# The turning of the ternary weights and the tile pipeline of the last layer in one block

## Chip, cores and metric

One Trainium2 (trn2) chip, one core. The metric is the device time of one execution of the whole program in microseconds, the median of several runs. The program has four layers; the change is in the last one, the ternary feed-forward.

## The reference

```python
# x is (32, 64, 256) float32, so 2048 tokens of 256
x = x + _L0_xattn_ref(_layernorm(x), ctx_1024, ...)
x = x + _L0_ffn_ref(_layernorm(x), ...)
x = x + _L1_xattn_ref(_layernorm(x), ctx_1024, ...)
x = x + _L1_ffn_ref(_layernorm(x), W_fc, W_proj)      # the layer of the change

def _L1_ffn_ref(x, W_fc, W_proj):                     # DIM 256, HIDDEN 1024
    w1 = _ternary_weight(W_fc, 64)                    # groups of 64: -scale, 0 or +scale
    h = jnp.square(jax.nn.relu(jnp.einsum('bsd,hd->bsh', x, w1)))
    hn = _rms_norm(h)
    w2 = _ternary_weight(W_proj, 64)
    return jnp.einsum('bsh,dh->bsd', hn, w2)
```

## The kernel before

The last layer, `ffn_ternary`, works on 16 tiles of 128 tokens. Its ternary weights were rounded during an earlier layer and lie in SBUF in the layout of the inputs; a first block turns them: 8 groups of four TensorE transposes into four PSUM banks, which ScalarE (even groups) and VectorE (odd groups) copy to `w1` and `w2`. A second block is a software pipeline over the tiles: load, layer norm (VectorE and GpSimd), transpose of x, the product with `w1`, rectify and square, transpose of h, the product with `w2`, residual and store. `pipeline(eng, total, per, [(lag, stage), ...], lead)` runs in each step every stage on the tile that entered `lag` steps ago; the first `lead * per` steps and the last ones are straight code, the rest is a loop. Two semaphore clears with barriers separate the layers, and a block ends with a meeting of all engines. The turning uses the same PSUM banks (`h_ps`, `ht_ps`) as the pipeline.

Of the kernel before, what the change touches and what calls it, by code (L numbers as in the profile page):

```python
# [16 lines left out]
P = 128  # L17
TOKENS = 2048
DIM = 256
# [1909 lines left out]
def ffn_ternary(nc, x_in, x_out, ternary, w1, w2, ident, minus_half):  # L1929
# [5 lines left out]
    HIDDEN = 1024  # L1935
# [4 lines left out]
    W = NH * DIM  # L1940

    with ExitStack() as stack:
# [5 lines left out]
        def sem(name):  # L1948
            return layer_semaphore(nc, stack, held, "f_" + name)

        def bank(name, shape):
# [12 lines left out]
        turned_made = sem("turned_made")  # L1964
        turned_out = [sem(f"turned_out{i}") for i in range(2)]
        banks = [h_ps[0], h_ps[1], ht_ps[0], ht_ps[1]]
        TURNS = 2 * W // BANK

        turns = [(0, [(a, k) for a in range(g * 4, g * 4 + 4)], w1[:, k, g * BANK:(g + 1) * BANK])
                 for k in range(DK) for g in range(NH // 4)]  # L1970
        turns += [(1, [(a, c) for c in (2 * g, 2 * g + 1) for a in range(DK)],
                   w2[:, 2 * g:2 * g + 2, :].rearrange("p c d -> p (c d)")) for g in range(NH // 2)]

        with nc.Block() as block:
            @block.tensor
            def _(pe):
                for n, (i, blocks, _) in enumerate(turns):
                    if n >= 4:
                        pe.wait_ge(turned_out[n % 2], n // 2 - 1)
                    cols = (DIM, HIDDEN)[i]  # L1980
                    for at, (a, b) in enumerate(blocks):
                        first = i * W + a * cols + b * P
                        mm = pe.transpose(banks[n % 4][:, at * P:(at + 1) * P], ternary[:, first:first + P],
                                          ident[:])
                    mm.then_inc(turned_made, 1)

            @block.scalar
            def _(act):
                for n, (_, _, dst) in enumerate(turns):
                    if n % 2 == 0:  # L1990
                        act.wait_ge(turned_made, n + 1)
                        act.copy(dst, banks[n % 4][:]).then_inc(turned_out[0], 1)

            @block.vector
            def _(dve):
                for n, (_, _, dst) in enumerate(turns):
                    if n % 2 == 1:
                        dve.wait_ge(turned_made, n + 1)
                        dve.tensor_copy(dst, banks[n % 4][:]).then_inc(turned_out[1], 1)


        xt = sb("xt", [P, 2, DIM])
        xres = sb("xres", [P, 2, DIM])
        stats = sb("stats", [P, 6])
# [20 lines left out]
        with nc.Block() as block:  # L2025
# [17 lines left out]

            @block.tensor
            def _(pe):
                def hidden(u):
                    pe.wait_ge(xnt_lo, u.n + 1)
                    for i in range(NB):
                        wait(pe, relu_made, (u.n - 1) * NB + i + 1)
                        for a in range(2):  # L2050
                            for k in range(DK):
                                mm = pe.matmul(h_ps[i][:], xnt[:, u.m, a, k, :], w1[:, k, i * BANK:(i + 1) * BANK],  # L2052
                                               start=(a + k == 0), stop=(a == 1 and k == DK - 1))
                        mm.then_inc(h_made, 1)

                def turn_h(u):
                    pe.wait_ge(square_made, u.n + 1)
                    for i in range(NB):
                        wait(pe, ht_lo, (u.n - 1) * NB + i + 1)
                        for b in range(BANK // P):  # L2060
                            c = i * (BANK // P) + b
                            mm = pe.transpose(ht_ps[i][:, b * P:(b + 1) * P], h[:, u.m, c * P:(c + 1) * P], ident[:])  # L2062
                        mm.then_inc(ht_made, 1)

                def output(u):
                    wait(pe, res_made, u.n - 1)
                    for c in range(NH):
                        if c % (BANK // P) == 0:
                            pe.wait_ge(ht_lo, u.n * NB + c // (BANK // P) + 1)
                        for a in range(2):  # L2070
                            mm = pe.matmul(o_ps[u.m][:], ht[:, u.m, a, c, :], w2[:, c, :],  # L2071
                                           start=(a + c == 0), stop=(a == 1 and c == NH - 1))
                    mm.then_inc(o_made, 1)

                def turn_x(u):
                    pe.wait_ge(xn_made, u.n + 1)
                    wait(pe, xnt_lo, u.n)
                    for k in range(DK):
                        mm = pe.transpose(xt_ps[:, k, :], xn[:, u.m, k * P:(k + 1) * P], ident[:])
                    mm.then_inc(xnt_made, 1)  # L2080

                pipeline(pe, TILES, 2, [(2, hidden), (1, turn_x), (4, output), (3, turn_h)], 3)

            @block.scalar
            def _(act):
                def rectify(u):
                    wait(act, square_made, u.n)
                    for i in range(NB):
                        act.wait_ge(h_made, u.n * NB + i + 1)
                        act.activation(relu[:, i * BANK:(i + 1) * BANK], h_ps[i][:], ACT.Relu).then_inc(relu_made, 1)  # L2090

                def sum_squares(u):
                    act.wait_ge(square_made, u.n + 1)
                    wait(act, msq_made, u.n - 1)
                    wait(act, ssq_made, u.n)
                    act.activation(spare[:], h[:, u.m, :], ACT.Square, accum_out=ssq[:, u.m:u.m + 1]).then_inc(ssq_made, 1)

                def h_high(u):
                    wait(act, o_made, u.n - 1)
                    for i in range(NB):  # L2100
                        act.wait_ge(ht_made, u.n * NB + i + 1)
                        act.copy(ht[:, u.m, 0, 4 * i:4 * i + 4, :].rearrange("p c n -> p (c n)"), ht_ps[i][:]).then_inc(ht_hi, 1)  # L2102

                def x_high(u):
                    act.wait_ge(xnt_made, u.n + 1)
                    wait(act, h_made, (u.n - 1) * NB)
                    act.copy(xnt[:, u.m, 0], xt_ps[:]).then_inc(xnt_hi, 1)

                pipeline(act, TILES, 2, [(2, rectify), (1, x_high), (3, sum_squares), (3, h_high)], 3)

            @block.vector
            def _(dve):
                def h_low(u):
                    for i in range(NB):
                        dve.wait_ge(ht_hi, u.n * NB + i + 1)  # L2115
                        dve.tensor_tensor(ht[:, u.m, 1, 4 * i:4 * i + 4, :].rearrange("p c n -> p (c n)"), ht_ps[i][:],  # L2116
                                          f32(ht[:, u.m, 0, 4 * i:4 * i + 4, :]).rearrange("p c n -> p (c n)"),
                                          ALU.subtract).then_inc(ht_lo, 1)

                def layer_norm(u):  # L2120
                    dve.wait_ge(x_in_t[u.m], 16 * (u.j + 1))
                    dve.bn_stats(stats[:], xt[:, u.m, :]).then_inc(stats_made, 1)  # L2122
                    wait(dve, xn_made, u.n)
                    dve.wait_ge(stats_made, u.n + 1)
                    stand(dve, passed)
                    dve.bn_aggr(meanvar[:], stats[:]).then_inc(meanvar_made, 1)  # L2126

                def layer_norm_apply(u):
                    dve.wait_ge(rstd_made, u.n + 1)
                    wait(dve, xnt_made, u.n - 1)  # L2130
                    dve.tensor_scalar(xn[:, u.m, :], xt[:, u.m, :], meanvar[:, 0:1], rstd[:], ALU.subtract,  # L2131
                                      ALU.mult).then_inc(xn_made, 1)

                def x_low(u):
                    dve.wait_ge(xnt_hi, u.n + 1)
                    dve.tensor_tensor(xnt[:, u.m, 1], xt_ps[:], f32(xnt[:, u.m, 0]), ALU.subtract).then_inc(xnt_lo, 1)

                def add_residual(u):
                    dve.wait_ge(o_made, u.n + 1)
                    dve.wait_ge(rnorm_made, u.n + 1)  # L2140
                    dve.wait_ge(xres_in[u.m], 16 * (u.j + 1))  # L2141
                    dve.scalar_tensor_tensor(out=xres[:, u.m, :], in0=o_ps[u.m][:], scalar=rnorm[:, u.m:u.m + 1],  # L2142
                                             in1=xres[:, u.m, :], op0=ALU.mult, op1=ALU.add).then_inc(res_made, 1)

                pipeline(dve, TILES, 2, [(0, layer_norm), (1, x_low), (0, layer_norm_apply), (4, add_residual),
                                         (3, h_low)], 3)

# [129 lines left out]
```

## Time and profile before

| | |
|---|---|
| time before, median of 3 runs | 964.11 us (961.06 to 964.38) |
| time of the profiled execution | 957.16 us |
| span of the profiled execution | 955.5 us |
| TensorE matmuls busy (all layers) | 797.4 us, 83% |
| VectorE busy | 655.0 us, 69% |
| mean granted TensorE clock | 0.926 of full speed |
| ternary layer in the trace | from 847.99 us to the end at 955.5 us |

The busy shares are of the whole program. The change touches only the last layer, so the times that matter are read from its stretch of the trace; 1 us is 0.10% of the whole.

### The profile page before, as it was taken

Reading aid. Unit: us, or ns where it says so; the run is one execution under the profiler, and the core shown is the slowest. Engines: PE = TensorE matmul, PEld = TensorE weight load, DVE = VectorE, ACT = ScalarE, POOL = GpSimd, SP = SyncE. Lnnn points to the kernel's source line nnn. Section 1 sums busy time; section 2 is a strip of 40 time slices with the busy share of each in tenths; the row PEclk is TensorE's granted clock in tenths of the full one; section 3 lists DMA queues with packets and bytes.
Section 4 is the critical chain, followed back from the end, with each engine's and each line's share of the span. In section 5 each row is a group of like instructions: output and inputs, shape, how many; then the busy total and the mean of one; then the engine's idle time right before and its main releaser. Section 6 shows DMA issues by size and latency. Waiting matters only on the chain. (4 is left out here: it accounts for less than half of the span.)

```text
span 955.5 us, 21138 instructions
## 1 busy us (share of the span) xinstructions
PE 797.4 (83%) x5992; PEld 667.0 (70%) x5992; DVE 655.0 (69%) x1561; ACT 489.3 (51%) x1088; POOL 547.5 (57%) x838
## 2 busy tenths in 40 slices
PE   1588998856728999369999999999999999748997
PEld 1456776646617888358888888888888888646886
DVE  4488888826435778347777777777777787516784
ACT  2367777621115555225555655655655655415664
POOL 6478989822663887245555555555555554205663
PEclk9989999965568999769999999999999999988999
DMA  3724334449224333210111111111011111001221
GB/s 110 190 80 170 143 137 155 160 153 353 78 99 172 105 103 105 72 31 12 38 43 43 41 42 41 36 41 39 25 30 36 41 42 40 7 17 51 77 70 56
DMA packets 67041, 78.41 MB, mean 82 GB/s; under 512 B 15130, under 2 KB 59422, under 8 KB 66210
## 3 DMA queue, kind: packets, MB, share of 16 engines
q1 hardware_dynamic: 59282, 51.44, 17.1%
q10 hardware_dynamic: 4624, 17.83, 4.7%
q0 software_dynamic: 3072, 8.39, 2.8%
q8 instruction: 29, 0.48, 0.2%
q14 instruction: 34, 0.28, 0.1%
HBM read 42.11 MB, written 35.52 MB: 81 GB/s over the span
## 5 line engine op out<-in xcount | busy, mean ns | idle before, releaser
L1878 POOL TENSOR_TENSOR w_rnorm<-w_ssq,minus_half 128x4 f32<-128x4 f32 x128 | 128.7, 1017 | 18.1 <-DVE w_ssq L1782 17.2
L1871 POOL TENSOR_TENSOR w_pn<-w_probs,w_rsums 128x256 f32<-128x256 f32 x64 | 39.3, 615 | 130.9 <-DVE w_rsums L1790 130.9
L1646 PE MATMUL w_q_ps<-w_weights,w_xnt 128*128 128x512 f32 x384 | 109.9, 423 | 4.6 <-DVE w_qn L1798 3.6
L1701 PE MATMUL w_o_ps<-w_weights,e_weights 128*128 128x256 f32 x768 | 108.0, 291 | 1.4 <-DVE e_weights L1806 1.4
L1782 DVE TENSOR_REDUCE w_ssq<-w_squares 128x4 f32<-128x516 f32 x128 | 84.6, 687 | 22.7 <-ACT w_squares L1729 20.8
L1701 PEld LDWEIGHTS w_o_ps<-w_weights,e_weights 128*128 128x128 f32 x768 | 96.6, 192 | 1.7 <-DVE e_weights L1806 1.7
L1750 ACT CAST e_weights<-w_y_ps 128x512 fp32r<-128x512 f32 x64 | 37.7, 589 | 96.5 <-PE w_y_ps L1690 96.5
L1646 PEld LDWEIGHTS w_q_ps<-w_weights,w_xnt 128*128 128x128 f32 x384 | 69.2, 193 | 25.3 <-DVE w_qn L1798 4.6
L1798 DVE TENSOR_TENSOR w_qn<-w_q_ps,w_rnorm 128x512 f32<-128x512 f32 x64 | 44.2, 691 | 54.2 <-POOL w_rnorm L1878 46.9
L679 POOL TENSOR_TENSOR n_kb<-n_kt,n_mask 128x512 f32<-128x512 f32 x64 | 64.8, 1042 | 2.8 <-ACT n_kt L516 2.8
L1729 ACT ACTIVATE w_squares<-w_q_ps 128x512 f32<-128x512 f32 x64 | 38.4, 600 | 49.0 <-PE w_q_ps L1646 49.0
L1653 PE MATMUL w_k_ps<-w_weights,w_cts 128*128 128x512 f32 x192 | 56.9, 406 | 0.0
L1806 DVE TENSOR_TENSOR e_weights<-w_y_ps,e_weights 128x512 fp32r<-128x512 f32 x64 | 43.7, 683 | 17.7 <-ACT e_weights L1750 16.5
L1016 PE MATMUL e_wide_ps<-e_weights,e_xbt 128*128 x234 | 49.9, 350 | 3.1 <-issue 1.5
L670 POOL TENSOR_TENSOR n_pn<-n_probs,n_rsums 128x768 f32<-128x768 f32 (+1 forms) x32 | 38.8, 1233 | 21.9 <-DVE n_rsums L621 21.9
L1690 PE MATMUL w_y_ps<-w_pt,w_cdup 64*128 64x128 f32 x512 | 46.3, 300 | 0.1
L1798 DVE TENSOR_TENSOR w_kn<-w_k_ps,w_rnorm 128x512 f32<-128x512 f32 x64 | 44.3, 692 | 1.6 <-POOL w_rnorm L1878 1.6
L1016 PEld LDWEIGHTS e_wide_ps<-e_weights,e_xbt 128*128 128x128 f32 x234 | 38.4, 195 | 9.4 <-issue 8.7
L1740 ACT ACTIVATE w_qt<-w_turn_ps,w_gains 128x512 f32<-128x512 f32 x64 | 44.0, 688 | 0.3 <-PE w_turn_ps L1671 0.3
L1634 PE MATMUL w_s_ps<-w_kt,w_qt 128*64 128x64 f32 x1024 | 43.9, 228 | 0.0
L1653 PEld LDWEIGHTS w_k_ps<-w_weights,w_cts 128*128 128x128 f32 x192 | 37.2, 194 | 9.2
L1634 PEld LDWEIGHTS w_s_ps<-w_kt,w_qt 128*64 128x64 f32 x1024 | 35.0, 137 | 10.6 <-issue 10.5
(246 smaller groups left out, 2100.7 us busy)
## 6 DMA issues: line engine op xcount, KB each, us to landing
rows_scratch<-n_zeros ACTq DMA_DIRECT2D x17, 1024.0 KB, 4.4
e_xb<-rows_scratch SPq DMA_DIRECT2D x39, 128.0 KB, 2.0
rows_scratch<-e_yb SPq DMA_DIRECT2D x39, 128.0 KB, 1.7
n_xt<-in_x_dram SPq DMA_DIRECT2D x16, 128.0 KB, 2.7
n_xres<-in_x_dram SPq DMA_DIRECT2D x16, 128.0 KB, 2.1
x_scratch<-n_xres SPq DMA_DIRECT2D x16, 128.0 KB, 1.7
ternary<-x_scratch SPq DMA_DIRECT2D x4, 512.0 KB, 6.5
w_weights_raw<-in_w_wo_dram SPq DMA_DIRECT2D x1, 2048.0 KB, 13.6
```

What stands on the lines that cost most here:

```text
L679: pool.tensor_tensor(kb[:, u.m % 2, c, b], kt[:, c, None, b * SEQ:(b + 1) * SEQ].to_broadcast([P, HC, SEQ]), mask[:, :, None].to_broadcast ...
L1016: mm = pe.matmul(wide_ps[s % 2][:, 0:GU], xbt[:, s % 2, a, k, :], w1[:, b, bass.ds(expert_of[s], 1), k * GU:(k + 1) * GU].rearrange("p e n ...
L1634: mm = pe.matmul(s_ps[half, h, :], qt[:, u.m % 2, h, half], kt[:, u.m % 2, h, half], start=True, stop=True)
L1646: mm = pe.matmul(q_ps[:], xnt[:, a, k, :], wq[:, b, k, cols], start=(a + b + k == 0), stop=(b == 1 and k == DK - 1))
L1653: mm = pe.matmul(k_ps[:], cts[:, s, a, :], wk[:, b, cols], start=(a + b == 0), stop=(b == 1))
L1690: mm = pe.matmul(y_ps[:, par, 0:PAIRS, b * SEQ:(b + 1) * SEQ], cdup[rows, s, b, :], pt[rows, :, b * SEQ:(b + 1) * SEQ], start=True, stop=True)
L1701: mm = pe.matmul(o_ps[:, 0:DIM], y[:, a, h, :], w.product(b, q * QUAD + h), start=(q + h + a + b == 0), stop=(q == NQ - 1 and h == QUAD - ...
L1740: act.activation(qt[:, u.m % 2], turn_ps[:], ACT.Copy, scale=gains[:, 2:3]).then_inc(qt_out, 1)
L1782: dve.tensor_reduce(ssq[:, i, :], squares[:, i], X, ALU.add).then_inc(ssq_made, 1)
L1798: dve.tensor_tensor(out[:, u.m % 2, :].rearrange("p (h d) -> p h d", h=QUAD), ps[:].rearrange("p (h d) -> p h d", h=QUAD), rnorm[:, i, :, ...
L1806: dve.tensor_tensor(y_by_bank(1), y_ps[:, :, 0:PAIRS, :], f32(y_by_bank(0)), ALU.subtract).then_inc(y_lo, 1)
L1878: pool.tensor_tensor(rnorm[:, i, :], ssq[:, i, :], minus_half[:].to_broadcast([P, QUAD]), ALU.pow).then_inc(rnorm_made, 1)
```

## The change

The separate block of the turning is gone. Its three instruction streams stand now at the head of the pipeline block: TensorE's transposes first, then a wait until both copying engines are done, then its pipeline; ScalarE's copies ahead of its pipeline; VectorE's copies, all of them, ahead of its pipeline. SyncE (loads and stores) and GpSimd had no part in the turning, so nothing stands ahead of their pipelines. The instructions and their sizes are the same; one end of a block falls away.

```diff
--- before.py
+++ after.py
@@ -1971,34 +1971,6 @@
         turns += [(1, [(a, c) for c in (2 * g, 2 * g + 1) for a in range(DK)],
                    w2[:, 2 * g:2 * g + 2, :].rearrange("p c d -> p (c d)")) for g in range(NH // 2)]
 
-        with nc.Block() as block:
-            @block.tensor
-            def _(pe):
-                for n, (i, blocks, _) in enumerate(turns):
-                    if n >= 4:
-                        pe.wait_ge(turned_out[n % 2], n // 2 - 1)
-                    cols = (DIM, HIDDEN)[i]
-                    for at, (a, b) in enumerate(blocks):
-                        first = i * W + a * cols + b * P
-                        mm = pe.transpose(banks[n % 4][:, at * P:(at + 1) * P], ternary[:, first:first + P],
-                                          ident[:])
-                    mm.then_inc(turned_made, 1)
-
-            @block.scalar
-            def _(act):
-                for n, (_, _, dst) in enumerate(turns):
-                    if n % 2 == 0:
-                        act.wait_ge(turned_made, n + 1)
-                        act.copy(dst, banks[n % 4][:]).then_inc(turned_out[0], 1)
-
-            @block.vector
-            def _(dve):
-                for n, (_, _, dst) in enumerate(turns):
-                    if n % 2 == 1:
-                        dve.wait_ge(turned_made, n + 1)
-                        dve.tensor_copy(dst, banks[n % 4][:]).then_inc(turned_out[1], 1)
-
-
         xt = sb("xt", [P, 2, DIM])
         xres = sb("xres", [P, 2, DIM])
         stats = sb("stats", [P, 6])
@@ -2043,6 +2015,16 @@
 
             @block.tensor
             def _(pe):
+                for n, (i, blocks, _) in enumerate(turns):
+                    if n >= 4:
+                        pe.wait_ge(turned_out[n % 2], n // 2 - 1)
+                    cols = (DIM, HIDDEN)[i]
+                    for at, (a, b) in enumerate(blocks):
+                        first = i * W + a * cols + b * P
+                        mm = pe.transpose(banks[n % 4][:, at * P:(at + 1) * P], ternary[:, first:first + P],
+                                          ident[:])
+                    mm.then_inc(turned_made, 1)
+
                 def hidden(u):
                     pe.wait_ge(xnt_lo, u.n + 1)
                     for i in range(NB):
@@ -2079,10 +2061,20 @@
                         mm = pe.transpose(xt_ps[:, k, :], xn[:, u.m, k * P:(k + 1) * P], ident[:])
                     mm.then_inc(xnt_made, 1)
 
+                def turn_first():
+                    pe.wait_ge(turned_out[0], TURNS // 2)
+                    pe.wait_ge(turned_out[1], TURNS // 2)
+
+                turn_first()
                 pipeline(pe, TILES, 2, [(2, hidden), (1, turn_x), (4, output), (3, turn_h)], 3)
 
             @block.scalar
             def _(act):
+                for n, (_, _, dst) in enumerate(turns):
+                    if n % 2 == 0:
+                        act.wait_ge(turned_made, n + 1)
+                        act.copy(dst, banks[n % 4][:]).then_inc(turned_out[0], 1)
+
                 def rectify(u):
                     wait(act, square_made, u.n)
                     for i in range(NB):
@@ -2142,6 +2134,13 @@
                     dve.scalar_tensor_tensor(out=xres[:, u.m, :], in0=o_ps[u.m][:], scalar=rnorm[:, u.m:u.m + 1],
                                              in1=xres[:, u.m, :], op0=ALU.mult, op1=ALU.add).then_inc(res_made, 1)
 
+                def turned_low(first, end):
+                    for n, (_, _, dst) in enumerate(turns):
+                        if n % 2 == 1 and first <= n < end:
+                            dve.wait_ge(turned_made, n + 1)
+                            dve.tensor_copy(dst, banks[n % 4][:]).then_inc(turned_out[1], 1)
+
+                turned_low(0, TURNS)
                 pipeline(dve, TILES, 2, [(0, layer_norm), (1, x_low), (0, layer_norm_apply), (4, add_residual),
                                          (3, h_low)], 3)
```

## Rows read from the trace of the kernel before

**Rows 1.** Timeline, from the turning to the first product: start, us, engine, line, operation.

```profile
847.99 1.57 PEld L1983 LDWEIGHTS f_h_ps<-ident,ternary 128*128 128x128 f32 x8 [4.00 <-issue]
...
853.39 0.69 DVE L1999 CAST e_weights<-f_ht_ps 128x512 fp32r<-128x512 f32 x1 [0.18 <-PE f_ht_ps L1983]
854.35 8.77 SPq L2030 DMA_DIRECT2D f_xt<-x_scratch  x4
858.30 0.43 DVE L2122 BATCH_NORM_STATS2 f_stats<-f_xt 128x6 f32<-128x256 f32 x1 [4.22 <-DMA f_xt<-x_scratch]
...
862.24 3.40 PE L2052 MATMUL f_h_ps<-e_weights,f_xnt 128*128 128x512 f32 x8 [0.92 <-DVE f_xnt L2136]
```

**Rows 2.** Windows of 2 us: busy by engine (PE, PEld, DVE, ACT, POOL), PE clock, DMA.

```profile
848.00:850.00 2.00, 1.98 (x10) 2.00 (x11) 0.01 (x1) 0.59 (x1) 0.00 (x0) 0.50 0.00 0
...
862.00:864.00 2.00, 1.76 (x4) 1.47 (x5) 1.12 (x4) 0.00 (x0) 0.62 (x3) 0.50 0.08 20
```

**Rows 3.** Chain that ended last, its longest pieces in the last tiles: start, us, piece.

```profile
939.88 1.86 PE f_h_ps L2052 x8
```

## Prediction

> Where the change acts, no engine is the limit. The turning starts at 847.99 us and ends with VectorE's last copy at 854.08 (853.39 + 0.69). Only then is the load of the first tile issued, at 854.35, and VectorE idles 4.22 us until its statistics start at 858.30 [rows 1]. What stands there is a wait on one load behind the end of the block.
>
> The change moves that load beside the turning. Issued near 848 it needs about 3.95 us (854.35 to 858.30) and lands near 852, two microseconds before VectorE is through with its copies [rows 1]. VectorE's order keeps all copies ahead of the layer norm, so the layer norm doesn't overlap the turning; it starts right behind the last copy, near 854.1. The sum is 858.30 - 854.08, less a small gap: 4.2 us off the path. GpSimd's part of the layer norm, the transposes of x and the first product keep their lengths and move up together. The turning itself, the loop and the drain stay as they are, and nothing in them waits for what the change moves.
>
> The clock adds a second term of uncertain sign. The first product ran at a granted clock of 0.50 [rows 2] and took 3.40 us [rows 1], against 1.86 us for the same eight matmuls late in the layer [rows 3]. TensorE's idle stretch shrinks from about 7 to about 3 us. If the clock then stays up, up to 1.5 us more is gained; I take it as unlikely, since the turning itself, behind 4.00 us of idle [rows 1], ran at 0.50 too [rows 2], and count nothing.
>
> The strongest way to the other side: the longer straight code, or the shifted start, disturbs the fill of the pipeline or the loop, and a tenth of a microsecond more per tile with some cost of fetching the code eats the gain and leaves about 969 us.
>
> I predict 959.9 us, from 957.0 to 962.6. Faster by over 0.5%: 0.33; within 0.5%: 0.61; slower by over 0.5%: 0.06.

## Result and profile after

Ten runs of each kernel were made. The changed kernel took 954.58 us in the median (951.52 to 960.91), the kernel before 962.35 us (957.45 to 965.24); the ratio is 0.9946 with a 95% interval of 0.9924 to 0.9968, so 5.2 us less, with 3.1 to 7.3 us as bounds. The two medians alone lie 7.8 us apart (0.9919), outside these bounds, and why the ratio gives less isn't shown. To the median of 26 other runs of the kernel before, 960.43 us, the distance is 5.9 us. The two profiled executions hide the gain: their spans are 955.6 us after and 955.5 us before. What the change did is read from the last layer alone.

The page of after, its span and busy times:

```profile
span 955.6 us, 21128 instructions
PE 804.1 (84%) x5992; PEld 674.2 (71%) x5992; DVE 656.8 (69%) x1561; ACT 488.8 (51%) x1088; POOL 545.1 (57%) x838
```

The timeline of after from the end of the layer before to the first product, which answers to [rows 1]:

```profile
849.43 0.33 SPq L1607 DMA_DIRECT2D x_scratch<-w_xres  x1
852.71 16.26 SPq L2002 DMA_DIRECT2D f_xt<-x_scratch  x5
...
852.76 1.94 PE L2024 MATMUL f_h_ps<-ident,ternary 128*128 128x128 f32 x8 [3.82 <-PEq L74]
...
857.97 0.69 DVE L2141 CAST e_weights<-f_ht_ps 128x512 fp32r<-128x512 f32 x1 [0.18 <-PE f_ht_ps L2024]
858.58 0.42 DVE L2114 BATCH_NORM_STATS2 f_stats<-f_xt 128x6 f32<-128x256 f32 x1
...
860.99 0.41 PE L2061 MATMUL f_xt_ps<-ident,f_xn 128*128 128x128 f32 x2 [3.06 <-DVE f_xn L2123]
...
862.32 3.54 PE L2034 MATMUL f_h_ps<-e_weights,f_xnt 128*128 128x512 f32 x8 [0.92 <-DVE f_xnt L2128]
```

The load is issued with the first transposes (852.71), and the statistics (858.58) follow the last copy without a wait; the 4.22 us behind `<-DMA f_xt` [rows 1] are gone. VectorE's list of waits between 846 and 870 us (us in total, times, longest) had the load as its second entry before:

```profile
DVE f_stats L2122 <- DMA f_xt<-x_scratch: 4.2, 1, 4.2
```

The list of after has no DMA in it. The 3.5 us behind ScalarE stood there before too, as 3.7 us:

```profile
DVE e_weights L2141 <- PE f_h_ps L2024: 5.5, 2, 5.3
DVE f_xnt L2128 <- ACT f_xnt L2099: 3.5, 2, 3.1
DVE w_xres L1855 <- PE w_o_ps L1701: 3.0, 1, 3.0
DVE f_xn L2123 <- POOL f_rstd L2169: 1.5, 2, 1.1
DVE e_weights L2141 <- PE f_ht_ps L2024: 1.0, 2, 0.8
```

The window of 2 us that answers to [rows 2] (busy of PE, PEld, DVE, ACT, POOL, then the granted clock, DMA share, GB/s) and the piece of the chain that answers to [rows 3]:

```profile
862.00:864.00 2.00, 1.68 (x5) 1.35 (x6) 1.20 (x4) 0.00 (x0) 0.71 (x2) 0.66 0.16 47
```

```profile
940.07 1.85 PE f_h_ps L2034 x8
```

The first product still runs mostly at the lower level of the clock (3.54 us, 3.40 before), and late in the layer the same eight matmuls take the same time. Finer windows show where the clock changes. Before, it was at its lower level (0.50) as the product began and came back near its end:

```profile
862.00:862.50 0.50, 0.26 (x1) 0.26 (x2) 0.34 (x2) 0.00 (x0) 0.31 (x1) 0.50 0.11 35
865.00:865.50 0.50, 0.50 (x4) 0.37 (x3) 0.00 (x0) 0.00 (x0) 0.00 (x0) 0.94 0.00 0
```

After, it was still at full speed as the product began and fell some 0.3 us later:

```profile
862.00:862.50 0.50, 0.18 (x1) 0.18 (x2) 0.27 (x1) 0.00 (x0) 0.50 (x1) 1.00 0.65 189
862.50:863.00 0.50, 0.50 (x2) 0.45 (x3) 0.39 (x2) 0.00 (x0) 0.07 (x1) 0.64 0.00 0
```

The layer in three parts, from the first transpose of the turning to the end of the span (all kernels of this study; worked out from the starts in their timelines and the spans, which are printed to 0.1 us, so the last two columns are good to about 0.05 us):

| kernel | turning's start to first statistics | to first product | to the end | layer |
|---|---|---|---|---|
| before | 10.28 | 3.94 | 93.26 | 107.48 |
| after | 5.82 | 3.74 | 93.28 | 102.84 |
| two blocks, loads in the first | 6.28 | 3.69 | 93.49 | 103.46 |
| one block, loads wait for the turning | 8.29 | 4.01 | 93.49 | 105.79 |
| one block, statistics ahead of the last copy | 4.89 | 3.75 | 94.05 | 102.69 |
| two blocks, loads held back by about 3 us | 11.15 | 3.94 | 93.61 | 108.70 |

The layer became 4.64 us shorter, 4.46 of it before the first statistics. Everything ahead of the layer is the same code, yet the turning starts 4.74 us later in the trace of after (852.76 against 848.02), which makes the two spans look equal. 3.31 of these 4.74 us are there when the layer before begins its loads (400.65 us after, 397.34 before).

One more difference lies in the DMA traffic. In the trace of before, a packet of the instruction queue stands among the packets of the first loads. The transfers between 855 and 858 us, before:

```profile
DMA packets 286, 0.28 MB, mean 92 GB/s; under 512 B 31, under 2 KB 285, under 8 KB 285
q1 hardware_dynamic: 285, 0.26, 29.1%
q8 instruction: 1, 0.02, 3.4%
f_xt<-x_scratch SPq DMA_DIRECT2D x1, 128.0 KB, 3.9
```

and between 856.6 and 858.3 us of the same trace, a strip of GB/s in 40 slices:

```profile
GB/s 0 0 0 0 0 0 0 0 24 0 0 24 0 24 0 24 0 0 24 0 0 24 0 24 0 24 0 24 24 24 24 24 24 24 24 0 0 0 0 0
DMA packets 18, 0.02 MB, mean 10 GB/s; under 512 B 2, under 2 KB 18, under 8 KB 18
```

The first two loads have 288 packets, 18 for each of 16 engines if they are spread evenly. One large packet of the instruction queue, a code packet, took 3.4% of 16 engines over 3 us, which is 1.6 us of one engine. It begins at 855.3 us, as the load's own packets do. Between 855.3 and 856.6 us these lines stand for the same trace:

```profile
q1 hardware_dynamic: 270, 0.25, 61.4%
q8 instruction: 1, 0.02, 7.9%
```

270 packets are 15 engines' shares of 18. Then no packet begins until 856.9 us, when the code packet ends (855.3 + 1.6), and from there exactly 18 packets come in one by one until 858.1 us. In the trace of after the same loads have the DMA engines for themselves, from 852.7 to 856.7 us:

```profile
DMA packets 288, 0.26 MB, mean 66 GB/s; under 512 B 32, under 2 KB 288, under 8 KB 288
q1 hardware_dynamic: 288, 0.26, 23.2%
f_xt<-x_scratch SPq DMA_DIRECT2D x2, 128.0 KB, 2.1
```

They land after 2.1 us and not after 3.9. Here the code packet begins at 868.4 us.

The Trainium skill, "DMA: Bandwidth & Descriptors", section "Queues, rings and completion order", says that each DMA engine takes turns between the queues that have work for it and drains a whole packet of one before it goes on. The trace of before agrees as far as it goes: the packets that it shows late are as many as one engine's share, behind a packet of 16 KB that took 1.6 us.

### The profile page after: what moved, and what is told of

Its sections match the earlier page's. It is cut to its first block and busy times, and to the rows that moved or that the text cites. A ratio compares the mean times of both kernels' runs of the same rounds, so it can differ in the third digit from the quotient of the medians.

```text
span 955.6 us, 21128 instructions
## 1 busy us (share of the span) xinstructions
PE 804.1 (84%) x5992; PEld 674.2 (71%) x5992; DVE 656.8 (69%) x1561; ACT 488.8 (51%) x1088; POOL 545.1 (57%) x838
## 5 line engine op out<-in xcount | busy, mean ns | idle before, releaser
L1646 PE MATMUL w_q_ps<-w_weights,w_xnt 128*128 128x512 f32 x384 | 108.8, 419 | 5.9 <-DVE w_qn L1798 4.9
L1701 PE MATMUL w_o_ps<-w_weights,e_weights 128*128 128x256 f32 x768 | 110.0, 294 | 1.4 <-DVE e_weights L1806 1.4
```

The lines of the kernel that those rows point to most:

```text
L1646: mm = pe.matmul(q_ps[:], xnt[:, a, k, :], wq[:, b, k, cols], start=(a + b + k == 0), stop=(b == 1 and k == DK - 1))
L1701: mm = pe.matmul(o_ps[:, 0:DIM], y[:, a, h, :], w.product(b, q * QUAD + h), start=(q + h + a + b == 0), stop=(q == NQ - 1 and h == QUAD - ...
```

## Experiments

### The second block kept, the first two loads in the first block

```diff
+        xt = sb("xt", [P, 2, DIM])
+        x_in_t = [sem(f"x_in_t{i}") for i in range(2)]
         with nc.Block() as block:               # the block of the turning
+            @block.sync
+            def _(sp):
+                for n in range(2):
+                    sp.dma_start(xt[:, n, :], x_in[bass.ds(n, 1)].rearrange("a p d -> p (a d)")).then_inc(x_in_t[n], 16)
...
                 def load(u):                    # in the second block
+                    if isinstance(u.n, int) and u.n < 2:
+                        return
```

> The two blocks of the kernel before stay, with their end and their branch; only the loads of the first two tiles are issued by SyncE at the head of the turning block. The layer, from the first transpose of the turning to the end of the span, took 107.5 us before and 102.9 us with the whole change. Theory A: what the change took away is the landing of the first load, which stood alone behind the last copy. Then VectorE starts its statistics within 0.3 to 0.5 us of the last copy, the layer takes 103.1 to 103.6 us, and the ratio to the kernel before is near 0.996. Rival B: the second block itself costs, by the meeting of the engines, the branch and the fetch of its code. Then VectorE still starts 1.5 us or more after the last copy although the data lie there, and the layer takes 104.5 to 107.5 us.

Measured: 954.9 us in the median of 9 runs, ratio 0.9944 (0.9917 to 0.9971) to the 26 runs of the kernel before with the median of 960.43 us, which also serve the next ratios; the layer took 103.46 us. The timeline around the block's end, last copy and first statistics:

```profile
859.11 0.69 DVE L2006 CAST e_weights<-f_ht_ps 128x512 fp32r<-128x512 f32 x1 [0.18 <-PE f_ht_ps L1990]
860.12 0.43 DVE L2130 BATCH_NORM_STATS2 f_stats<-f_xt 128x6 f32<-128x256 f32 x1 [0.32 <-PEq L1976]
```

0.32 us lie between them, now behind the block's end (`PEq`) and not behind a load. Theory A holds and rival B falls: the second block costs 0.3 us at this place and 0.6 us in the whole layer (103.46 against 102.84), the load's place was worth the rest. A code packet comes in this trace too, from 861.2 to 862.5 us, 1.4 us behind the last copy, but the loads have landed by then.

### One block, the loads held back until the turning is done

```diff
+                for s in range(2):
+                    sp.wait_ge(turned_out[s], TURNS // 2)
                 pipeline(sp, TILES, 2, [(0, load), (6, store), (4, load_res)], 3)
```

> The changed kernel in one block, but SyncE waits until both copying engines have finished the turning before it issues the first load, so nothing of the load lies beside the turning. Before, the first load was issued at 854.35 us and its statistics began at 858.30, 3.9 us later, with one 16 KB packet of the instruction queue among the load's packets from 855 us; with the change the same load landed in about 2.1 us, with no such packet among its packets. Theory A1: the 3.9 us are the plain latency of a load behind an idle queue. Then statistics start 4.0 to 4.3 us after the last copy and the layer takes 107 us, as before. Theory A2: 2.1 us are latency and 1.8 us came from the code packet on one of the DMA engines that carried the load, brought there by the entry into the second block. Then, with no entry there, statistics start 2.2 to 2.6 us after the last copy, the layer takes about 105.2 us, and the ratio is near 0.9975. Rival B (the second block's end is the cost, not the load): the layer takes about 103 us, as with the whole change.

Measured: 959.41 us in the median of 12 runs, ratio 0.9994 (0.997 to 1.0019); the layer took 105.79 us. The timeline:

```profile
858.65 0.69 DVE L2143 CAST e_weights<-f_ht_ps 128x512 fp32r<-128x512 f32 x1 [0.18 <-PE f_ht_ps L2026]
859.43 13.07 SPq L2002 DMA_DIRECT2D f_xt<-x_scratch  x5
861.60 0.43 DVE L2116 BATCH_NORM_STATS2 f_stats<-f_xt 128x6 f32<-128x256 f32 x1 [2.26 <-DMA f_xt<-x_scratch]
```

Without the overlap the merged block loses 2.47 us of the 4.46 us that it had gained before the first statistics. The load takes 2.17 us from issue to statistics, with no code packet near it (it begins at 871.9 us). A1 and B fall; A2 gives the length of the load. The layer is 0.6 us longer than the 105.2 us that A2 gave: the way to the first product (4.01 us) and the rest (93.49 us) took 0.5 us more than with the change (3.74 and 93.28 us). The times alone don't tell A2 from A1, since the interval holds both 0.9975 and 1.

### The load issued behind the code packet

```diff
+        pause = sb("pause", [P, HIDDEN])
+        paused = sem("paused")
...
+                sp.wait_ge(paused, PAUSES)      # PAUSES = 3, in the second block
                 pipeline(sp, TILES, 2, [(0, load), (6, store), (4, load_res)], 3)
...
+                for n in range(PAUSES):
+                    wait(pool, paused, n)
+                    pool.memset(pause[:], 0.0).then_inc(paused, 1)
                 pipeline(pool, TILES, 2, [(0, layer_norm_root), (2, square), (3, root)], 3)
```

> The kernel before with its two blocks, and one thing added: in the second block SyncE issues the first load only after three chained GpSimd fills of 128 x 1024 (0.96 us for one such fill in the trace of before, so about 3.1 us of pause). In the trace of before the 16 KB packet of the instruction queue began 0.7 to 1.2 us behind the issue of the first load and took 3.4% of 16 engines over 3 us, which is 1.6 us of one engine; the last packets of the load came after it. Here that packet, if the entry into the second block brings it, has passed when the load is issued. Theory A2 (2.1 us are latency, 1.8 us the code packet in the load's way): issue to statistics takes 2.1 to 2.3 us instead of 3.95, and the layer, 107.5 us before, takes 107.5 + 3.1 - 1.8 = 108.8 us. Rival (the first load of a block takes 3.9 us for another reason, as the meeting of the engines or an idle queue): issue to statistics stays at 3.8 to 4.0 us and the layer takes 110.6 us.

Measured: the layer took 108.70 us, where A2 gave 108.8 and its rival 110.6 (one run: 965.38 us, beside one of 959.63 for the kernel before, which says nothing about 1 us). That the layer meets A2 within 0.1 us is in part luck: the load was issued 2.8 us later behind the start of the turning and not 3.1, and the part behind the first product was 0.35 us longer. The timeline:

```profile
861.12 2.97 POOL L2178 MEMSET f_pause<- 128x1024 f32 x3 [17.92 <-POOLq L1975]
864.11 6.85 SPq L2033 DMA_DIRECT2D f_xt<-x_scratch  x4
866.15 0.43 DVE L2126 BATCH_NORM_STATS2 f_stats<-f_xt 128x6 f32<-128x256 f32 x1 [5.31 <-DMA f_xt<-x_scratch]
```

and the DMA traffic between 861 and 864 us, ahead of the load:

```profile
DMA packets 1, 0.02 MB, mean 5 GB/s; under 512 B 0, under 2 KB 0, under 8 KB 0
q8 instruction: 1, 0.02, 1.9%
```

The code packet comes with the second block again and is through before 864 us; alone it takes 1.9% of 16 engines over 3 us, 0.9 us of one engine. The load behind it takes 2.04 us and not 3.95. The blocks, the load and the meeting of the engines are the same; the load comes about 3 us later in the block and without the company of the code packet. That it is the packet and not the earlier moment is read from the trace of before: there the load's first packets moved 1.0 us behind the issue, as they did here (864.11 and 865.1), and only one engine's share of them was late.

### The statistics of the first tile ahead of VectorE's last copy

```diff
                 def layer_norm(u):
+                    if isinstance(u.n, int) and u.n == 0 and u.m == 0:
+                        return
+                    first_part(u)               # the old body of layer_norm
...
-                turned_low(0, TURNS)
+                turned_low(0, TURNS - 2)
+                first_part(Unit(0, 0, 0))
+                turned_low(TURNS - 2, TURNS)
```

> The changed kernel, with VectorE's statistics of the first tile ahead of its last copy of the turning instead of behind it. In the changed kernel all four copies come first and the statistics start at once behind the last, so the layer norm doesn't overlap the turning. Theory A: the load has landed by about 2.1 to 2.5 us behind its issue, long before the last copy, so the statistics start without a wait on the load, GpSimd's root runs beside the last copy, and the first product starts about 1 us earlier; the layer takes about 101.9 us instead of 102.9. Rival: the load lands late (3.9 us behind its issue, as before the change); then VectorE waits for it with the last copy behind, and the gain is under 0.5 us. In time alone 1 us is 0.1% and can't be told from noise; the trace decides.

Measured: 957.05 us in the median of 10 runs, ratio to the kernel before 0.9967 (0.9945 to 0.9989); the layer took 102.69 us, 0.15 less than with the change, where 1 us was expected. The timeline:

```profile
858.90 0.42 DVE L2119 BATCH_NORM_STATS2 f_stats<-f_xt 128x6 f32<-128x256 f32 x1
...
862.65 2.82 PE L2034 MATMUL f_h_ps<-e_weights,f_xnt 128*128 128x512 f32 x8 [0.92 <-DVE f_xnt L2133]
...
866.88 3.78 PE L2034 MATMUL f_h_ps<-e_weights,f_xnt 128*128 128x512 f32 x8 [0.98 <-DVE f_xnt L2133]
```

The first half came as expected: no wait on the load, and the first product starts 8.64 us behind the turning's start instead of 9.56, 0.92 earlier. The second half failed: the second product took 3.78 us, against 2.13 us in the trace of after. Windows of this kernel, and the same window of after behind them:

```profile
866.00:868.00 2.00, 1.12 (x3) 0.93 (x4) 1.60 (x2) 0.37 (x2) 1.82 (x1) 0.50 0.00 0
868.00:870.00 2.00, 2.00 (x6) 1.55 (x5) 0.74 (x3) 0.60 (x1) 0.87 (x3) 0.50 0.31 95
```

```profile
868.00:870.00 2.00, 2.00 (x14) 1.69 (x13) 1.13 (x3) 1.16 (x3) 0.92 (x3) 1.00 0.14 42
```

The granted clock was at its lower level (0.50) through the second product here, and back at full speed in after. The first product had gained from it: it ran in part at full speed and took 2.82 us, against 3.54. So the second product began 1.64 us earlier than with the change, and its 1.65 us more took all of that back: the third product begins 18.06 us behind the start of the turning, with the change 18.05. The 0.15 us by which the layer is shorter come later and are no more than two traces may differ. One trace each doesn't show whether the low stretch would fall there every time.

## Why the prediction was right about the cause and short on the size

**Main cause.** Right. The kernel became faster because the load of the first tile no longer stands alone behind the end of the turning block. Before, VectorE waited 4.22 us for it between its last copy and the first statistics; after, the load is issued with the first transposes (852.71 us) and VectorE waits for nothing there. The layer, from the start of the turning to the end, went from 107.48 to 102.84 us. Two runs show that it is the place of the load, not the missing block. With the two blocks kept and only the first two loads issued in the first, the layer took 103.46 us and the kernel gave the same ratio to before as the whole change (0.9944 against 0.9946); the second block itself is worth the 0.6 us that remain, at most. With one block but the loads held back until the turning was over, the ratio was 0.9994 and the layer took 105.79 us.

**What the 4.2 us consist of.** The prediction took the 3.95 us from issue to statistics for the time of the load itself. That was wrong in kind, though it did no harm to the sum. The load takes 2.0 to 2.2 us: 2.17 us in one block behind the turning, 2.04 us in two blocks when it was issued about 3 us later. The other 1.8 to 1.9 us came from one 16 KB packet of the instruction queue, which came with the entry into the second block and took 1.6 us of one DMA engine beside the load; the 18 late packets are one engine's even share of the 288 of the first two loads. When the load was issued behind that packet, in otherwise the same two blocks, the layer took 108.70 us, where a plain 3.95 us load would have given 110.6. So the gain before the first statistics, 4.46 us, is about 2.0 us of load, 1.9 us of code packet in its way, 0.3 us between the last copy and the issue of the load, and 0.2 us of a turning and a step to the statistics that were each a little shorter. The profile doesn't name the DMA engine of a packet. That code packet and late packets shared one is inferred: 270 packets had begun by 856.6 us, and the other 18 began only from 856.9 us on, when the code packet was through.

The Trainium skill, "DMA: Bandwidth & Descriptors", section "Anatomy of one DMA — SWDGE (gpsimd) path", gives for a transfer issued by GpSimd about 2.0 us of fixed time plus bytes over 436 GB/s. For 128 KB that is an estimate of 2.3 us. These loads are issued by SyncE and not by GpSimd, and took 2.04 and 2.17 us to their first use, a little less.

**No real overlap of the layer norm.** Right. VectorE's copies stand first in its order, so the statistics began at 858.58 us, right behind the last copy, although the load had landed near 855. With the statistics put ahead of the last copy the first product started 0.92 us earlier and was 0.72 us shorter, but the layer became only 0.15 us shorter, because the second product then ran at half the clock (3.78 us against 2.13).

**The clock.** Counting nothing for the first product came out in its size, 3.54 us after the change and 3.40 before, but not for the reason given. The prediction took it that the clock would be low as the product began, since the turning had run at 0.50. The turning did so only in its first part; the clock was back at full speed from about 851.4 us on (855.8 after the change). In the longer idle stretch of before, it fell again at about 858.2 us, ahead of the product, and came back at 865.0 us, 0.6 us before the product's end. After the change it stayed up through the shorter idle stretch and fell some 0.3 us into the product, for the rest of it. So one product has its fast part at the end and the other at the start; that they came out nearly alike was luck, as far as these traces show. A small part came where none was counted: the clock was still at full speed when the transposes of x ran (0.41 us against 0.69), and the way from the statistics to the first product shrank from 3.94 to 3.74 us. The turning itself became 0.16 us shorter (6.06 to 5.90, first transpose to the end of the last copy), no more than traces differ by: with other kernels of this study whose turning is the same it took 5.83 to 6.03 us.

**Loop and drain.** Right. From the first product to the end the layer took 93.26 us before and 93.28 after; the feared cost of longer straight code isn't there. The other kernels took 93.49 to 94.05 us for this part, so tenths of a microsecond in it are within what two traces differ by.

**The size.** This is the step that was a little off. The sum of 4.2 us measured 4.64 us in the layer, 0.48% of the time before: 4.3 us between the last copy and the statistics, 0.16 us in the turning and 0.20 us on the way to the first product. The whole kernel gained 5.2 us by the ratio (3.1 to 7.3), which holds both numbers; taken from the 964.11 us that the forecast started from, that ratio gives 958.9 us, 1.0 below the forecast. The median, 954.58 us, lies 5.3 us below the forecast of 959.9 and under the range's low end of 957.0, for two reasons: the 4.2 us were subtracted from a median of three runs, 964.11 us, and ten runs of the same kernel gave 962.35; and runs of the changed kernel spread from 951.52 to 960.91 us. What the medians gained beyond the layer's 4.64 us has no cause in these traces. The spread of the runs goes along with the granted clock, which lies in 26 runs of the kernel before between 0.928 (954.23 us) and 0.909 (964.37 us); its mean was 0.919 there and 0.925 in the ten runs of the changed kernel. Whether the change has a part in that isn't shown. The likeliest case was put within 0.5%, and the ratio of 0.9946 lies just outside it, with an interval that reaches both sides.

## What to carry to other kernels

When a block ends and the next begins with a load, look for the idle engine behind `<-DMA` at the seam; issuing that load one stage earlier gave most of the gain here even with the blocks apart (4.0 of 4.6 us). Look also at the instruction queue's packets at that moment: here code for the next stage shared a DMA engine with the first load, by the count of its packets, and nearly doubled the time to its first use. And judge a gain of half a per cent by the stretch that changed: here two traces had equal spans (955.5 and 955.6 us), while the layer was 4.64 us shorter, hidden by a start 4.74 us later in code that hadn't changed.

## What was new about the hardware

A single 16 KB code packet lengthened a 128 KB load from about 2.1 to 3.95 us. With no packet of a load moving beside it, the packet took 0.9 to 1.4 us of one DMA engine in the other traces; among the load's packets it took 1.6 us. In the three traces with two blocks it came 1.2 to 1.4 us behind the last copy of the first block, whether the loads were issued before it, with it or behind it; with one block it came 11.5 to 18.6 us behind the start of the turning, where no packet of a load moved at the same time.
